# Graph attention beside a sort: per-edge q and head weights move to PSUM, the q scan and the q-by-k product run in two halves

## The diff under test

Per-edge q (`q_edge`) and the head weights that multiply v (`a_weight`) become PSUM tiles that share two banks. For room, the flags cover 32 features (1024 elements) instead of 64, and the three operations that used 2048 (q scan, q-by-k product, final scan) run as two halves. The exponential is run twice, once into PSUM and once, as before, into `a_msg`.

```diff
-        q_edge = a.take(CH * A_RUN)
...
-        a_go = psum[:, 4 * 512:4 * 512 + CH * A_RUN]
+        HALF_F = CH // 2
+        a_go = psum[:, 4 * 512:4 * 512 + HALF_F * A_RUN]
+        q_edge = psum[:, 6 * 512:6 * 512 + HALF_F * A_RUN]
+        a_weight = psum[:, 6 * 512:6 * 512 + A_HEADS * A_RUN]
...
-                nc.scalar.copy(a_go.rearrange("p (f j) -> p f j", j=A_RUN), bc(a_nst[:, None, :], [P, CH, A_RUN]))
+                nc.scalar.copy(a_go.rearrange("p (f j) -> p f j", j=A_RUN), bc(a_nst[:, None, :], [P, HALF_F, A_RUN]))
...
             def weigh(c):
                 act.wait_ge(a_scored, c + 1)
+                nc.scalar.activation(a_weight, a_score, ACT.Exp)
                 nc.scalar.activation(a_msg[:, CH * A_RUN:], a_score, ACT.Exp).then_inc(a_weighed, 1)
...
             def score(c):
                 dve.wait_ge(a_laid, c + 1)
-                step(V.tensor_tensor_scan(q_edge, a_go, q_fm, 0.0, ALU.mult, ALU.add))
                 k_f = kv[c % 2][:, :, 0:CH].rearrange("p j f -> p f j")
-                step(tt(a_prod.rearrange("p (f j) -> p f j", j=A_RUN), q_edge.rearrange("p (f j) -> p f j", j=A_RUN), k_f, ALU.mult))
+                for half in range(2):
+                    at = slice(half * HALF_F * A_RUN, (half + 1) * HALF_F * A_RUN)
+                    step(V.tensor_tensor_scan(q_edge, a_go, q_fm[:, at], 0.0, ALU.mult, ALU.add))
+                    step(tt(a_prod[:, at].rearrange("p (f j) -> p f j", j=A_RUN), q_edge.rearrange("p (f j) -> p f j", j=A_RUN),
+                            k_f[:, half * HALF_F:(half + 1) * HALF_F], ALU.mult))
...
-                w = a_msg[:, CH * A_RUN:].rearrange("p (h j) -> p h j", j=A_RUN)
+                w = a_weight.rearrange("p (h j) -> p h j", j=A_RUN)
...
-                step(V.tensor_tensor_scan(a_sum[:, 0:CH * A_RUN], a_go, a_msg[:, 0:CH * A_RUN], 0.0, ALU.mult, ALU.add))
+                for half in range(2):
+                    at = slice(half * HALF_F * A_RUN, (half + 1) * HALF_F * A_RUN)
+                    last = V.tensor_tensor_scan(a_sum[:, at], a_go, a_msg[:, at], 0.0, ALU.mult, ALU.add)
+                step(last)
```

## What the kernel has to compute

```python
def _L1_attn_ref(q, k, v, edge_index):          # 5000 rows of k and v, 8 heads of 8; q = layer norm of the tokens
    src_idx, dst_idx = edge_index[0], edge_index[1]
    score = jnp.clip(jnp.sum(kf[src_idx] * qf[dst_idx], axis=-1, keepdims=True) / SCALE, -5.0, 5.0)
    score = jnp.exp(score)
    msg = vf[src_idx] * score
    wV = jax.ops.segment_sum(msg, dst_idx, num_segments=num_seg)
    Z = jax.ops.segment_sum(score, dst_idx, num_segments=num_seg)
    return (wV / (Z + 1e-06)).reshape(batch_size, node_num, -1)
...
x = x + conv(_gn(x), weight)
t = _to_tokens(x)
t = t + _L1_attn_ref(_ln_t(t), k, v, edges)
t = t + _L1_ffn_ref(_ln_t(t), ...)               # second graph attention and the experts
```

## Baseline

| | |
|---|---|
| median of three runs | 3876.17 us |
| the profiled execution, its span | 3864.69 us, 3862.5 us |
| VectorE (DVE) busy | 1964.2 us (51%) |
| GpSimd (POOL) busy | 1888.4 us (49%) |
| TensorE (PE) busy | 1309.3 us (34%) |
| ScalarE (ACT) busy | 559.9 us (14%) |
| gathers of k and v rows (L668, `in_kv`) | 640, 765.8 us busy, mean 1197 ns |

### Its profile

One profiled execution on the slowest core, in us unless ns is written; L12 is line 12 of the kernel. 1 busy time (PEld: TensorE's weight loads), 2 busy tenths in 40 slices (PEclk: granted clock), 3 DMA queues, 4 the chain that ended last, 5 costly groups with the idle time before them and its releaser, 6 DMA issues.

```text
span 3862.5 us, 33860 instructions
## 1 busy us (share of the span) xinstructions
PE 1309.3 (34%) x12474; PEld 1043.3 (27%) x12474; DVE 1964.2 (51%) x3000; ACT 559.9 (14%) x613; POOL 1888.4 (49%) x1768
## 2 busy tenths in 40 slices
PE   5640000000000001061165755545545545544224
PEld 4320000000000000040033644444544444444114
DVE  8786698777787784230001444434434434434136
ACT  1100022222212220010011111101101101102111
POOL 0007777877877757737713133343343343340533
PEclk9765555555555555555555777767766767767556
DMA  9002133333223323151221011111111111111001
GB/s 328 12 8 68 55 90 90 89 90 89 90 90 90 90 59 80 46 13 8 42 90 14 13 15 16 16 16 15 15 16 15 16 15 15 16 16 28 10 8 27
DMA packets 156178, 185.36 MB, mean 48 GB/s; under 512 B 94692, under 2 KB 114854, under 8 KB 150038
## 3 DMA queue, kind: packets, MB, share of 16 engines
q1 hardware_dynamic: 99602, 120.23, 10.5%
q0 software_dynamic: 56352, 62.34, 9.5%
HBM read 96.24 MB, written 86.23 MB: 47 GB/s over the span
## 4 chain that ended last, share of the span: by engine, by line
issue 28%; DVE 25%; PE 18%; POOL 12%; another core or an unknown queue 10%; ACT 3%; DMA 2%; SPq 1%; DVEq 0%; ACTq 0%; POOLq 0%
DVE arena L1278 14%; POOL arena L668 12%; PE psum L987 10%; DVE arena L1281 3%; PE psum L948 2%; PE psum L960 2%; PE psum L869 1%; DVE arena L1715 1%; PE psum L785 1%; DVE arena L1550 1%; DVE arena L1569 1%; DVE arena L1553 1%; DVE arena L1764 1%; DMA arena<-d_gdstq 1%
## 5 line engine op out<-in xcount | busy, mean ns | idle before, releaser
L1278 DVE TENSOR_TENSOR arena<-arena 128x512 f32<-128x512 f32 (+13 forms) x1371 | 1015.7, 779 | 271.9 <-DMA arena<-d_ac,arena 50.0
L987 PE MATMUL psum<-arena 128*128 128x128 bf16 x10080 | 723.9, 231 | 611.0 <-issue 549.3
L668 POOL DMA_INDIRECT arena<-in_kv,arena x640 | 765.8, 1197 | 195.5 <-issue 194.6
L987 PEld LDWEIGHTS psum<-arena 128*128 128x128 bf16 x10080 | 642.8, 103 | 681.6 <-issue 618.3
L668 POOL DMA_INDIRECT arena<-d_h,arena x668 | 633.4, 948 | 208.6 <-issue 208.6
L1281 DVE TENSOR_SCALAR arena<-arena 128x512 bf16<-128x512 f16 (+8 forms) x1054 | 308.6, 354 | 742.9 <-ACT arena L1179 494.2
L785 PE MATMUL psum<-arena 128*128 128x128 f32 (+4 forms) x568 | 118.7, 382 | 1396.5 <-DVEq L1353 1012.9
L785 PEld LDWEIGHTS psum<-arena 128*128 128x128 f32 (+4 forms) x568 | 93.6, 201 | 1423.1 <-DVEq L1353 1026.5
L668 POOL DMA_INDIRECT arena<-d_ad,arena x17 | 16.1, 948 | 836.8 <-DMA arena<-d_gdstq 836.2
L1278 DVE TENSOR_TENSOR arena<-psum,arena 128x512 f32<-128x512 f32 x137 | 92.3, 684 | 436.3 <-remote 221.1
L948 PE MATMUL psum<-arena 128*128 128x64 f32 x512 | 124.8, 426 | 261.3 <-ACT arena L1185 113.0
(11 more groups left out here) (155 smaller groups left out, 1419.9 us busy)
## 6 DMA issues: line engine op xcount, KB each, us to landing
d_gs<-arena SPq DMA_DIRECT2D x32, 768.0 KB, 4.0
d_as<-arena SPq DMA_DIRECT2D x20, 1152.0 KB
d_qseed<-arena SPq DMA_DIRECT2D x5, 4096.0 KB, 29.2
arena<-d_qseed SPq DMA_DIRECT2D x20, 1024.0 KB
arena<-d_h,arena POOLq DMA_INDIRECT x668
arena<-in_kv,arena POOLq DMA_INDIRECT x640
d_adseed<-arena SPq DMA_DIRECT2D x1, 4096.0 KB, 29.7
arena<-d_adseed SPq DMA_DIRECT2D x17, 128.0 KB
```

The costliest lines, as they stand in the source:

```text
L668: return pool.indirect_dma_start(out, None, table, bass.IndirectOffsetOnAxis(index[:, t:t + 1], 0))
L987: last = nc.tensor.matmul(ps[2 + turn_of(b, m)][:, k * PICK_W:(k + 1) * PICK_W], pick_hot[turn_of(b, m)][:, t, k * P:(k + 1) * P], h_split ...
L1278: return V.tensor_tensor(o, a_, b_, op)
```

## Measured

New time over old: 1.0092, so slower.

The changed kernel took 3915.07 us (median of 11 runs, 3903.33 to 3929.56) beside 3882.5 us of the kernel before in 11 runs: a ratio of 1.0092, 95% interval 1.0063 to 1.0121. Slower by 0.9%, where 3786 us was forecast. Its profiled execution took 3890.18 us, less than any of the 11; its span is 3887.9 us, 25.4 us longer than before.

What follows compares the result with a forecast made beforehand. GpSimd's gathers were taken to set the attention stage's pace; about 5.5 us saved a chunk ends GpSimd about 100 us sooner, of which 90 us was kept for VectorE's limits and added instructions, giving 3786 us, range 3760 to 3825 us.

Steps and rivals of the forecast that it cites:

- What held the gathers up: Attention stage: products with two SBUF operands stretch gathers from 0.95 to 4.32 and 3.49 us; a PSUM operand should not.
- About 100 us for GpSimd: Attention stage: some 5.5 us a chunk saved on gathers, products of chunks 0 to 17, so GpSimd ends about 100 us sooner.
- What follows the stage starts earlier by the same amount: After the attention stage: the rest of the kernel was to start earlier by the gain kept, 90 us.
- The added instructions: Halving in the attention stage: two scans and a product more per chunk, some 0.3 us by fixed costs, an estimate.
- VectorE as the limit that would eat some of it: Attention stage: VectorE, busy 74.34 us of 100, limits a chunk in denser stretches with sort steps; 90 us kept of about 100.
- VectorE's 131 us of waiting before the first scans: Attention stage: VectorE's first scan of a chunk waits for GpSimd's gathers, 131 us in sixteen chunks.
- this kernel's undisturbed gathers of 0.95 us: Attention stage: at 0.95 us a gather plus 0.30 us issue gap, 80 would fit into 100 us; 67 do.
- The way in which it could have ended slower: Attention-stage products: remaining SBUF operand still blocks GpSimd; about 0.5 us extra in each of 20 chunks, about 3886 us; slower 0.02.

## Looking back

### Why the forecast of a faster kernel was wrong

**The main cause.** The gathers became as fast as forecast, and beside gathers without a break the instruction streams of TensorE and SyncE ran slow (of SyncE's 161 register instructions in the stage 58 took over 0.5 us, where 1 had before). Where GpSimd gathers so, the transposed banks of the sort (four blocks each, turned by TensorE and copied out by ScalarE), 0.85 us apart before, come some 10.5 us apart. VectorE waits for them (once 35.75 us), the chunk behind is late, SyncE loads the indices of a next chunk late, and GpSimd itself waits for those (once 46.16 us). Over the 640 gathers of k and v 115.7 us of busy time were saved (765.8 to 650.1) and 121.3 us of idle time came back (195.5 to 316.8). Shown by experiment: the changed kernel with GpSimd resting twice a chunk for one memset of 1.83 us, and nothing else altered, has its banks 0.85 us apart again and takes 3852.46 us, 0.9943 of the kernel before, while the change itself stands at 1.0092.

**What held the gathers up: right.** The forecast said that products with two SBUF operands keep GpSimd from its work and that a PSUM operand ends this. After the change a gather during a product takes 0.94 or 0.95 us, where 4.32 and 3.49 us had been read. The Trainium skill (GPSIMD Engine Reference, § 1 Specifications) lists GpSimd's SBUF interfaces as shared with VectorE, in contention with VectorE's instructions that have two SBUF inputs, among others. The traces agree, with 4.32 us against 0.95 us.

**About 100 us for GpSimd: right in size, wrong in worth.** The busy time that went is 115.7 us. The step that failed is the next one, "What follows the stage starts earlier by the same amount": it took a faster gather to cost the others nothing, and put the waits that came back, 121.3 us of GpSimd's idle time, at nothing. The stage ended 13.6 us later in the profiled execution. The added instructions were sized nearly right: by the rows' means the halves cost 0.4 us a chunk, for which 0.3 us had been put.

**VectorE as the limit that would eat some of it: the wrong engine.** The forecast held back 10 us for dense stretches of VectorE. In 1100 to 1200 us of the changed kernel VectorE was busy for 47.28 us only; it waited for transposes, for which the forecast had no term, with TensorE busy for under 8 us in 100. It had read VectorE's 131 us of waiting before the first scans as waits for gathers (the row gives 68.6 us to ScalarE's copy of gathered q and 62.7 us to nothing that the profile shows). That wait did fall, to 69.6 us between 500 and 1300 us, while the one for transposed banks before the sort's products rose from 22.7 to 101.8 us.

**The holds had a second effect that I didn't look for.** In the kernel before, the two products stopped GpSimd for about 3 us each per chunk, and with those stops the others kept up; that rests put in GpSimd's queue cure the change is what shows it. The sign was in the trace before, in the second graph attention, at 2397 to 2445 us, where VectorE stands idle beside the gathers. There TensorE, with a long row of matmuls to do, comes down to one instruction, a weight load or a matmul, every 1.4 us, while a gather takes 0.95 us after 0.30 us of rest. The last gather of the stretch ends at 2437.45 us, and from 2445.25 us on 96 matmuls run in 6.16 us:

```profile
2422.69 0.10 PEld L987 LDWEIGHTS psum<-arena 128*128 128x128 bf16 x1 [2.72 <-issue]
2422.75 0.94 POOL L668 DMA_INDIRECT arena<-d_h,arena  x1 [0.30 <-issue]
2424.00 0.95 POOL L668 DMA_INDIRECT arena<-d_h,arena  x1 [0.30 <-issue]
2424.10 0.26 PE L987 MATMUL psum<-arena 128*128 128x128 bf16 x1 [2.54 <-issue]
2425.50 0.10 PEld L987 LDWEIGHTS psum<-arena 128*128 128x128 bf16 x1 [2.70 <-issue]
...
2445.25 6.16 PE L987 MATMUL psum<-arena 128*128 128x128 bf16 x96
```

A load and a matmul in 2.8 us make 11.2 us for the four transposes of a bank (an estimate), and the late banks are 9.8 to 11.2 us apart. The forecast used this kernel's undisturbed gathers of 0.95 us and left out what TensorE does beside them.

**The way in which it could have ended slower: the wrong one.** It was that the SBUF operand left in each product might hold GpSimd all the same. It didn't. Nor was it the added instructions: with the same instructions and both tiles in SBUF the kernel took 3847.28 us, 0.9932 of before, because two half products hold gathers up by less than a whole one. And with the kernel before altered only in that the products read one operand from PSUM, without halves, second exponential or new tiles, the gathers sped up to the same 1011 ns, the banks came some 10.5 us apart, and it took 3887.76 us, 1.0034 of before (interval 1.0005 to 1.0063).

**What stays open.** Nothing here shows by which path the gathers starve the other two. Whether the transposes themselves or their signals are late in the sort the trace doesn't settle: it puts the matmuls close behind the step that feeds them and the signals 0.03 us before ScalarE's copies, but the matmuls' ends are modelled. And 11.8 us of the 25.4 us between the two profiled executions lie behind the stage, in code that is the same in both; there the six profiled executions of this study spread from 2417.5 to 2429.8 us, the two kernels without halves at the low end, so a cause of its own isn't excluded.

### What to carry to other kernels

When a wait is to be taken from one engine, look in the trace for a stretch where that engine already runs without it, and read there what the others do: here the rows of TensorE beside unbroken gathers showed the slow pace in advance. A hold on one engine may be what keeps others going; if it is removed, a short rest in its place can help, and its length counts: one memset of 1.8 us twice a chunk gained 0.6% over the kernel before, and two each time lost 1.2%. Splitting an operation that holds another engine up can gain by itself: with the q-by-k product in two halves, and both operands of the products in SBUF, the kernel took 0.9932 of before.

### What the runs showed of the hardware that I had not expected

- Beside unbroken indirect gathers by GpSimd (0.95 us each, 0.30 us apart) the instruction streams of TensorE and SyncE were slow: one TensorE instruction per 1.4 us in the second graph attention, and in the records of SyncE 0.70 us for a register move that takes 0.03 us otherwise, at a DMA share of 0.2 to 0.3. ScalarE's and VectorE's own instructions kept their durations (0.59 us for a copy of 128x512 and 1.22 us for a product of 128x1024 in both kernels).
- One memset of 1.83 us after gathers 11 and 22 of a chunk, 2.63 us without a gather, ended it in this kernel.
- A product of 128x2048 with one operand in PSUM takes as long as with both in SBUF (3.62 and 3.65 us in the mean) and leaves the gathers alone (0.94 us); so does a scan that reads PSUM and SBUF (0.95 us).
